# Batch borders of a two-layer kernel: products and work moved into other places

**Trace summary.** One profiled execution on the slowest core, in us unless ns is written; L12 is line 12 of the kernel. 1 busy time (PEld: TensorE's weight loads), 2 busy tenths in 40 slices (PEclk: granted clock), 3 DMA queues, 4 the chain that ended last, 5 costly groups with the idle time before them and its releaser, 6 DMA issues. The chain is left out here.

```text
span 2681.0 us, 46235 instructions
## 1 busy us (share of the span) xinstructions
PE 2448.0 (91%) x15736; PEld 2131.1 (79%) x15736; DVE 1928.6 (72%) x4702; ACT 1283.4 (48%) x2866; POOL 340.8 (13%) x332
## 2 busy tenths in 40 slices
PE   4999999999999999999998999976999999659997
PEld 2898988989989899899897777864767777548886
DVE  4777777777777676777776777765777776369997
ACT  1555555555555555555554333324555454145552
POOL 4700000000000000000210233221222231110000
PEclk7999999999999999999999999987999999879999
DMA  4411102111121121111311101111010000021111
GB/s 140 139 61 67 56 39 81 47 47 72 55 72 48 47 73 47 55 65 55 101 58 34 32 29 51 35 58 62 30 42 31 31 30 19 18 96 34 52 36 44
DMA packets 82813, 146.68 MB, mean 55 GB/s; under 512 B 6368, under 2 KB 59888, under 8 KB 82304
## 3 DMA queue, kind: packets, MB, share of 16 engines
q1 hardware_dynamic: 79168, 133.62, 14.0%
q0 software_dynamic: 3520, 11.54, 1.5%
HBM read 61.15 MB, written 16.88 MB: 29 GB/s over the span
## 5 line engine op out<-in xcount | busy, mean ns | idle before, releaser
L647 ACT ACTIVATE att_probs<-att_probs,att_neg_top 128x128 f32<-128x128 f32 (+3 forms) x512 | 283.7, 555 | 304.9 <-DVE att_neg_top L737 301.7
L737 DVE CUSTOM_DVE_ANT_0 att_probs<-att_work,keep_causal 128x128 f32<-128x128 f32 (+3 forms) x512 | 229.0, 488 | 108.8 <-PE att_work L66 79.8
L64 PE MATMUL att_proj<-moef_first_hTh,att_staged 128*128 128x512 f32 x512 | 201.4, 393 | 8.9 <-DVE moef_first_hTl L71 6.6
L71 DVE TENSOR_TENSOR att_probs_tl<-att_work,att_probs_th 128x384 fp32r<-128x384 f32 (+1 forms) x384 | 206.1, 592 | 0.1
L66 PE MATMUL att_proj<-moef_first_hTh,att_staged 128*128 128x512 f32 x512 | 202.3, 395 | 0.0
L65 PE MATMUL att_proj<-moef_first_hTl,att_staged 128*128 128x512 f32 x512 | 201.9, 394 | 0.0
L627 ACT ACTIVATE att_qkTh<-att_proj 128x512 fp32r<-128x512 f32 x256 | 148.2, 587 | 87.2 <-PE att_proj L66 87.1
L535 PE MATMUL att_work<-keep_ident,att_probs 128*128 128x128 f32 x1280 | 165.1, 276 | 23.1 <-DVE att_probs L745 23.1
L659 ACT ACTIVATE att_probs_th<-att_work 128x384 fp32r<-128x384 f32 (+1 forms) x384 | 174.1, 532 | 14.9 <-PE att_work L535 14.7
L71 DVE TENSOR_TENSOR att_qkTl<-att_proj,att_qkTh 128x512 fp32r<-128x512 f32 x256 | 164.9, 682 | 20.5 <-ACT att_qkTh L627 20.5
L64 PE MATMUL att_work<-att_qkTh 128*128 128x128 f32 (+3 forms) x512 | 165.4, 323 | 13.8 <-DVE att_qkTl L71 11.8
(11 more groups left out here) (437 smaller groups left out, 7190.2 us busy)
## 6 DMA issues: line engine op xcount, KB each, us to landing
att_staged<-moef_arena SPq DMA_DIRECT2D x128, 512.0 KB, 2.9
att_x_in<-in_x_dram SPq DMA_DIRECT2D x8, 512.0 KB, 5.3
att_raw<-in_wqk_dram POOLq DMA_DIRECT2D x16, 256.0 KB, 3.2
att_x_res<-in_x_dram SPq DMA_DIRECT2D x8, 512.0 KB, 4.8
x<-att_raw SPq DMA_DIRECT2D x8, 512.0 KB, 3.3
moe_residual<-x SPq DMA_DIRECT2D x8, 512.0 KB, 4.6
x<-moe_y SPq DMA_DIRECT2D x8, 512.0 KB, 3.3
x<-gla_t SPq DMA_DIRECT2D x8, 512.0 KB, 2.9
```

What stands on the lines that cost most here:

```text
L64: nc.tensor.matmul(out, still[0], moving[0], start=start, stop=False, **kw)
L71: return nc.vector.tensor_tensor(out, whole, high.bitcast(F32), ALU.subtract)
L647: nc.scalar.activation(row, row, ACT.Exp, bias=neg_top[:, i:i + 1], scale=-1.0, accum_out=total[:, i:i + 1]).then_inc(exp_done.sem, 1)
L737: nc.vector.tensor_tensor_reduce(out=probs[:, off[i]:off[i + 1]], in0=work[:, bank, col:col + n], in1=keep["causal"][:, S - n:S], scale=-s ...
```

**Timings so far.**

| what | value |
|---|---|
| time, median of 3 runs | 2683.72 us |
| the profiled execution | 2682.99 us, span 2681.0 us |
| TensorE (PE) busy | 2448.0 us, 91% |
| VectorE (DVE) busy | 1928.6 us, 72% |
| ScalarE (ACT) busy | 1283.4 us, 48% |
| GpSimd (POOL) busy | 340.8 us, 13% |
| window 201 to 268 us (attention, one border) | PE busy 63.41 of 67 us, granted clock 1.00 |
| window 268 to 335 us (attention, no border) | PE busy 66.73 of 67 us, granted clock 1.00 |
| window 1541 to 1608 us (experts) | PE busy 62.36 of 67 us, granted clock 0.95 |
| window 1809 to 1876 us (linear attention begins) | PE busy 43.29 of 67 us, granted clock 0.73 |
| window 2278 to 2345 us (linear attention ends) | PE busy 47.52 of 67 us, granted clock 0.82 |

**Task.**

```python
h = layernorm(x) * (1 + ca) + sa
x = x + ga * attention(h)          # layer 0: 16 heads of 128, causal; layer 1: gated linear attention, 8 heads, chunks of 64, then a gated MLP
h = layernorm(x) * (1 + cb) + sb
x = x + gb * ffn(h)                # layer 0: top-4 of 128 experts, mixed from 8 shared bases; layer 1: MLP whose hidden rows keep the 2 largest of each 4
```

**Patch.** In attention the loop over batches is unrolled, so each batch is written out. At a border, the product of the last head's probabilities with v is issued right behind the next batch's first q and k projection, ahead of that batch's first scores; output projections of the last and the first pair are issued ahead of the transposes of the probabilities; on ACT and DVE the next batch's modulation and halves come ahead of the halves of z. In the experts, one part of the routing on DVE (`route_total`) is issued behind the first half of the last tile's `base` product, not ahead of both. In the first step of linear attention, copies on ACT and several pieces on DVE change places (the mask of the states ahead of that of the scores, the layer norm of the second batch ahead of the step, the low halves of late weights behind the first norm). In the last step with a core, output products go ahead of the last MLP products of the batch before, some of which are issued while the heads' norm is computed.

```diff
         def batches(eng, batch):
-            batch(0, True)
-            with eng.Fori(1, B - 1) as b:
-                batch(b, True)
-            batch(B - 1, False)
+            for b in range(B):
+                batch(b, b + 1 < B)
...
                         project_qk(r + 1, 0, r)
-                    if not (start and a == 0):
+                    if not (first and a == 0):
                         times_v(g - 1, r - 1 + a, 1 - a)
+                    if first and a == 0 and not start:
+
+                        project_out(g - 2, 0, NH - 2, False)
+                    if place == "next" and a == 0:
+                        project_out(g - 2, a, p * 2 + a - 2, False)
                     transpose_probs(g)
                     if a == 0 and not start:
                         project_v(r, p, False)
-                    if first and not start:
-
-                        out = project_out(g - 2, a, NH - 2 + a, False)
-                        if a == 1:
-                            out.then_inc(o_done.sem, 1)
+                    if first:
+                        if a == 1 and not start:
+                            project_out(g - 2, 1, NH - 1, False).then_inc(o_done.sem, 1)
                     elif place == "second" and a == 0:
                         if not (isinstance(b, int) and b == 0):
                             pe.wait_ge(o_used.sem, o_used.after(b - 1, 1))
                         project_out(g - 2, a, 0, True)
-                    elif not first:
+                    elif place != "next" or a == 1:
                         project_out(g - 2, a, p * 2 + a - 2, False)
...
                 if more:
                     pe.wait_ge(ht_ready.sem, ht_ready.done(b + 1))
                     project_qk((b + 1) * PAIRS, 0)
+                    times_v(b * NH + NH - 1, b * PAIRS + PAIRS - 1, 1)
                 else:
                     project_out(b * NH + NH - 2, 0, NH - 2, False)
                     times_v(b * NH + NH - 1, b * PAIRS + PAIRS - 1, 1)
@@ -650,10 +650,10 @@
...
-                    if not (start and a == 0):
-                        z_halves(g - 1, 1 - a)
                     if place == "next" and a == 1:
                         modulate(b + 1)
+                    if not (place == "first" and a == 0):
+                        z_halves(g - 1, 1 - a)
                     for n, (bank, lo, hi) in enumerate(pt_groups):
...
                 if more:
                     qk_halves((b + 1) * NH)
-                else:
-                    z_halves(b * NH + NH - 1, 1)
+                z_halves(b * NH + NH - 1, 1)
...
-                    if not (start and a == 0):
+                    if place == "next" and a == 1:
+                        ht_halves(b + 1)
+                    if not (place == "first" and a == 0):
                         z_halves(g - 1, 1 - a)
                     if place == "second" and a == 0 and not (isinstance(b, int) and b == 0):
                         add_residual(b - 1)
-                    if place == "next" and a == 1:
-                        ht_halves(b + 1)
...
                 if more:
                     qk_halves((b + 1) * NH)
-                else:
-                    z_halves(b * NH + NH - 1, 1)
+                z_halves(b * NH + NH - 1, 1)
+                if not more:
                     add_residual(b)
...
-                    if t == 3 and not last:
-                        route_total(link)
                     if t == 1 and last:
                         following.normalise(dve)
@@ -1327,6 +1324,8 @@
                         nc.vector.tensor_tensor(base[:, s, at], silu[:, s, at], gu[:, c, 1, :], ALU.mult).then_inc(base_done.sem, 1)
                         if t == 2 and c == 0 and not last:
                             route_best(b + 1, link)
+                        if t == 3 and c == 0 and not last:
+                            route_total(link)
...
-            def attention_core(now, back):
+            def attention_core(now, back, coming):
                 between = {0: [(chunk_products, 0)], 1: [(state_updates, 1)], 2: [(chunk_products, 1)]}
-                for c in range(ki):
+                for c in range(ki if coming or not now else ki - 1):
                     if now:
...
-                attention_core(now, back)
+                attention_core(now, back, coming)
                 if now:
                     outputs(*now, 0, chunks // 2)
                 if coming:
                     turn_rows(*coming)
+                elif now:
+                    outputs(*now, chunks // 2, chunks)
+                    down(*back, ki - 3)
+                    gate_up(*back, ki - 1)
                 if back:
                     down(*back, ki - 2)
-                    down(*back, ki - 1)
-                if now:
+                    if coming or not now:
+                        down(*back, ki - 1)
+                if now and coming:
                     outputs(*now, chunks // 2, chunks)
                 if coming:
                     low_rank(*coming)
@@ -1887,6 +1891,8 @@
                     queries_keys(*coming)
                 if now:
                     inputs(*now, now[0].on_done)
+                    if not coming:
+                        down(*back, ki - 1)
                 if coming:
...
             decay_logs(*first)
+            values_gates(*first, 0)
             decay_exps(*first)
             decay_lns(*first)
-            values_gates(*first, 0)
+            values_gates(*first, 1)
             decays(*first)
-            for t in range(1, TILES):
-                values_gates(*first, t)
+            values_gates(*first, 2)
+            values_gates(*first, 3)
             copy_keys(*first)
             spread_queries(*first)
...
                     head_squares(*now)
+                    if not coming:
+                        activate(*back, ki - 1)
+                        act_high(*back, ki - 1)
                 if coming:
...
             decay_queries_keys(*first)
+            layer_root(lanes[1])
+            normed_rows(lanes[1])
             for now, back, coming, later in steps():
                 if back:
                     low_half(*back, 2)
                 if now:
+                    own_blocks(*now, 0)
                     masked(*now, 0)
-                    own_blocks(*now, 0)
                 if back:
                     hidden(*back, 0)
-                if coming:
+                if coming and back:
...
-                    if not back:
-                        w.split_low(dve, "g_o", "g_down")
                 if back:
                     hidden(*back, 4)
                 if coming:
                     first_root(*coming)
                     root_norm(coming[0], coming[0].hn, coming[0].pre, rms1_root, coming[0].hn_done)
-                if back:
+                if not back:
+                    w.split_low(dve, "g_o", "g_down")
+                if back and coming:
...
-                if back:
+                if back and not now:
+                    hidden(*back, 5)
+                if back and (coming or not now):
...
+                if back and now and not coming:
+                    hidden(*back, 5)
                 if coming:
                     decay_minima(*coming)
-                if back:
+                if back and (coming or not now):
                     last_sum(*back)
                 if now:
                     out_low(*now)
+                if back and now and not coming:
+                    sum_up(*back)
...
                 if now:
                     add_out(*now)
+                if back and now and not coming:
+                    last_sum(*back)
```

More of the change, by code:

```diff
@@ L410, in _ @@
             sp.dma_start(x_in[:], tokens(io["x"], 0)).then_inc(x_loaded.sem, 16)
[L411 to L414, removed]
+            for b in range(B):
+                batch(b, b == 0, b == B - 1)
             sp.wait_ge(y_done.sem, y_done.done(B - 1))
```

**Estimate beforehand.** TensorE was taken to set the time in all three stages, busy 91% of the span. Savings of 24 + 14 + 4 + 12 = 54 us gave 2630 us, range 2608 to 2658 us.

**Effect.** Run time went down by 2.3%.

The changed kernel takes 2623.8 us (median of four runs, 2618.69 to 2625.56) against 2685.1 us for the kernel before, measured beside it: a ratio of 0.9768, with a 95% interval of 0.9753 to 0.9784. That is 61.3 us less, and 2623.8 us lies inside the predicted range of 2608 to 2658 us.

The account below looks back on a forecast made before the run.

Parts of the forecast that it names:

- Attention, forecast 24 us: Attention's batch borders and start: ready products fill about 38 us of TensorE waits; about 24 us expected back.
- The loop's end as the cause of VectorE's standstill: Behind the attention border: VectorE's 3.73 us standstill, waiting for no engine, is the batch loop's jump back; straight code avoids it.
- Experts, forecast 14 us and 4 us more from the clock: Experts: of 15.8 us waiting for the first `base` half, 14 us goes; perhaps 4 us more from matmuls slower behind the gap.
- Linear attention, forecast 12 us: Linear attention: states about 4 us sooner in the first step, the last step's 6.5 us norm wait filled; together some 12 us.
- The strongest way to the other side: Attention's seven borders: slower fetch of code met once stalls PE and DVE, late z halves add waits; about 2705 us; slower 0.06.

**Why the prediction held, and where a term was off.**

The main cause of the 61 us is that waits of TensorE, the engine that sets the time, were filled by products that were ready: 32.0 us of it in attention, 16.5 in the experts, 12 in linear attention, by the traces laid side by side. Undoing one part of the change at a time shows the same: the product with v put back behind the next batch's first scores cost 11.3 us, the output projections put back behind the transposes 19.3 us, the batches put back in a loop 14.2 us, the experts' routing piece put back 14.2 us, and linear attention put back 13.7 us. Those sum to more than the gain, because the parts lean on each other in attention: in the traces the first three make attention 10.1, 18.8 and 15.3 us longer, 44.2 us where the whole change made it 32.0 us shorter.

- **Attention, forecast 24 us, measured 32.0.** The mechanism held and the size was off: this is the step that missed. TensorE's waits in the stretch fell by 26 us (from 45.2 to 19.1 us), close to the 24; its busy time also fell, by 6.0 us with the same matmuls (1358.64 to 1352.64 us), and that I had left out.

  The forecast started from three kinds of wait, for probabilities, for the low halves of q and k and for turned rows, as 38 us "over seven borders and the start". They add up to 41.5 us; without the 3.9 us at the start, which the change does not fill, they are 37.6. That 24 came so near 26 is partly luck: I had taken 14 us off for the halves of z that now stand ahead of the first scores on VectorE. At the border looked at these cost nothing, as the first softmax row follows them with no idle time. 15.6 us of the three waits stayed for other reasons: 5.3 us at the start and 10.3 us for probabilities, with one wait of 0.82 us in each of the eight batches.

  The 6.0 us of busy time do not come from the clock: it is below full only in the first 25 us of both stretches, and what it takes there is the same (7.35 and 7.30 us, summed over windows of 5 us). A matmul of 0.39 us is followed by the next 0.23 us later while the queue flows, so each stop also adds a tail that counts as busy; with 27 stops fewer in the three kinds of wait that the change fills, 6.0 us is 0.22 us each (an estimate from these rows). With the output projections put back behind the transposes, 16 stops more came with 3.15 us more of busy time, 0.20 us each; with the product with v put back, 7 stops more came with only 0.11 us, but there the clock took 1.35 us less at the start. So the tail is the likely cause; it is not shown by a run of its own.
- **The loop's end as the cause of VectorE's standstill.** Held. With nothing but the batches written out, idle time of this kind ahead of the softmax fell from 19.8 to 2.9 us and the kernel gained 5 us. With the new order kept in a loop, a standstill of 2.5 to 2.7 us came back at each of five borders and cost TensorE 9.7 us of waits, and at four of them the granted clock then was 0.53 to 0.62 over the next 4 us; its busy time in attention was 6.4 us longer. What the forecast did not see is that the two parts need each other: unrolling is worth 5 us to the old order and 14 us to the new.
- **Experts, forecast 14 us and 4 us more from the clock, measured 16.5.** The wait of 15.8 us went altogether. One term was missing: the routing weights, now ready later, make TensorE wait 6.2 us. It was nearly made up for by two that came out larger. The wait gave 1.8 us more than forecast, and TensorE's busy time in the stretch fell from 294.92 to 287.79 us, 7.1 us, as the granted clock rose from 0.97 to 1.00: 15.8 - 6.2 + 7.1 is 16.7 us. Putting the routing piece back brought 4.8 us of busy time back, close to the 4 forecast; the other 2.3 us are not this move's. Part of them lies at the head of the stretch, where in the kernel before the clock was at half behind a wait of 1.97 us.
- **Linear attention, forecast 12 us.** The traces show 3.9 us in its first step, 0.9 us on the way and 8.5 us in its last one, 13.3 us up to the last output sum, of which 1 us is lost again in the MLP behind it (another 2.4 us in the sparse MLP, whose instructions did not change). The forecast of 4 us for the first step was close in the two traces, but that step varies with the clock by more than this (see below), so its size is not settled by them; the last step's wait of 6.50 us became 0.68 us.
- **The strongest way to the other side** was that code met once is fetched more slowly than a loop. It fell: 1.82 MB of instructions came in over the two queues, not 1.52 MB, and the standstills were fewer.

The sum was 54 us and 61.3 us came, nearly all of the difference being attention's.

**What to carry to other kernels.**

Where one engine sets the time, list its waits by what they wait for, and look in its own order for a product that is ready and stands behind the wait: here two such products of about 1.5 and 1.9 us, moved ahead by a few lines, filled two different waits at each batch border, and the stage gained somewhat more than the waits themselves, 32 us where 26 us of waits went. When a cover is moved from behind one wait to ahead of another, ask what it used to hide: here it hid the jump of a loop on another engine, and the loop had to be written out for the move to pay in full. A piece pushed later to free the engine comes due somewhere; read who waits for it next.

**What the runs showed of the hardware.**

- The jump back of a loop whose body is a whole batch stopped VectorE for 2.5 us and more with no engine to wait for, at each of five borders; the same instructions written out had no such stop above 0.5 us, though 0.30 MB more of them were brought in.
- A stop of TensorE of about 2 us can bring the lower of its two clock levels (1.2 and 2.4 GHz), and its length alone did not decide it. In the experts of the kernel before, seven stops of 2.12 to 2.37 us stand at the borders. Behind four of them the granted clock fell: behind the one of 2.36 us that ends at 1589.92 us it was 0.50 from 1590 to 1592 us, with matmuls of 0.63 us in place of 0.40. Behind three (2.30, 2.12 and 2.13 us) it stayed at 1.00. With the new order in a loop, five stops stand at the borders of attention: the one of 1.93 us left the clock at 1.00, and behind the other four (1.88 to 2.12 us) it fell. The stops of 1.2 to 1.5 us at the borders of attention in the kernel before all left it at 1.00.
- The length of the first step of linear attention varies with the clock, and TensorE's busy time with it. From the last rows of its first norm to its first output sum, the same instructions took 87.2 us at a mean granted clock of 0.75 in the kernel before, 92.2 us at 0.65 with only attention's loop written out, and 92.6 us at 0.65 with only linear attention put back; TensorE was busy for 55.9, 61.1 and 61.6 us of them. The new order took 79.5 us at 0.72 with the loop kept and 83.3 us at 0.69 in the changed kernel. A saving of 4 us read off one pair of traces there is within what the clock does.
